# Input products of the last tiles of two PEER layers computed in the fill and kept in scratch memory

**Trace summary.** How to read it: one execution, slowest core, us unless ns; L and a number is a source line. 1 busy time by engine, 2 the same in 40 slices (tenths; PEclk the granted TensorE clock), 3 DMA queues, 4 the chain that set the end, 5 groups by cost and what they waited for, 6 DMA issues and landing times. The chain is left out here.

```text
span 2410.5 us, 76032 instructions; the slowest of 8 cores (2400.3 to 2410.5 us)
## 1 busy us (share of the span) xinstructions
PE 2144.0 (89%) x31094; PEld 1598.6 (66%) x31094; DVE 2029.8 (84%) x6565; ACT 1455.6 (60%) x2402; POOL 1286.9 (53%) x1349
## 2 busy tenths in 40 slices
PE   3379999999999999966999975699999989779997
PEld 3168888888888889933565653488888974342323
DVE  7799999999999999558889947999999847749864
ACT  3657777777777777544656534577777641026781
POOL 2487777777777777411434232887887820001110
PEclk7689999999999999987999997799999999978998
DMA  8411000000000000010000007000000000021100
GB/s 223 146 40 77 7 7 8 9 8 7 7 7 7 7 9 3 3 61 0 1 1 1 1 1 233 2 23 16 16 8 7 3 3 1 23 57 22 26 9 10
DMA packets 64882, 66.42 MB, mean 28 GB/s; under 512 B 36902, under 2 KB 57494, under 8 KB 63126
## 3 DMA queue, kind: packets, MB, share of 16 engines
q1 hardware_dynamic: 64022, 60.71, 8.5%
q10 hardware_dynamic: 512, 0.85, 0.1%
HBM read 43.57 MB, written 17.83 MB: 25 GB/s over the span
## 5 line engine op out<-in xcount | busy, mean ns | idle before, releaser
L609 POOL TENSOR_SCALAR peer0b_left<-peer0b_iota,peer0b_ixT 128x128 f16<-128x128 f16 x512 | 437.1, 871 | 58.1 <-PE peer0b_psA L737 58.1
L697 PE MATMUL peer0b_psO<-peer_yTp,peer_keyin 128*128 128x128 f16 x6144 | 388.8, 220 | 0.0
L717 PE MATMUL peer0b_psX<-peer_keyout,peer0b_GP 128*128 128x256 f16 x3072 | 376.7, 273 | 0.0
L697 PEld LDWEIGHTS peer0b_psO<-peer_yTp,peer_keyin 128*128 128x128 f16 x6144 | 356.9, 98 | 18.9
L717 PEld LDWEIGHTS peer0b_psX<-peer_keyout,peer0b_GP 128*128 128x128 f16 x3072 | 289.9, 98 | 29.0
L795 ACT ACTIVATE peer0b_psO<-peer0b_psO 128x512 f32<-128x512 f32 x256 | 149.0, 582 | 144.8 <-PE peer0b_psO L697 143.7
L609 POOL TENSOR_SCALAR peer1b_left<-peer1b_iota,peer1b_ixT 128x128 f16<-128x128 f16 x256 | 218.1, 870 | 27.3 <-PE peer1b_psA L737 27.3
L697 PE MATMUL peer1b_psO<-peer_yTp,peer_keyin 128*128 128x128 f16 x3072 | 195.7, 221 | 0.0
L717 PE MATMUL peer1b_psX<-peer_keyout,peer1b_GP 128*128 128x256 f16 x1536 | 188.1, 273 | 0.0
L697 PEld LDWEIGHTS peer1b_psO<-peer_yTp,peer_keyin 128*128 128x128 f16 x3072 | 179.8, 99 | 8.6
L2430 ACT ACTIVATE attb_pt<-attb_psE 128x512 f32<-128x512 f32 x256 | 132.5, 605 | 53.0 <-PE attb_psE L2376 52.5
(11 more groups left out here) (437 smaller groups left out, 4884.2 us busy)
## 6 DMA issues: line engine op xcount, KB each, us to landing
peer_yTp<-yT_scratch SPq DMA_DIRECT2D x48, 128.0 KB, 2.1
all_x<-in_x SPq DMA_DIRECT2D x4, 1024.0 KB, 14.3
peer0a_raw<-in_key_inT SPq DMA_DIRECT2D x16, 256.0 KB, 3.6
yT_scratch<-peer0a_yTh SPq DMA_DIRECT2D x16, 256.0 KB, 4.2
peer0b_raw_out<-in_key_out SPq DMA_DIRECT2D x16, 256.0 KB, 3.0
keys_scratch<-peer_keyin SPq DMA_DIRECT2D x2, 2048.0 KB, 8.0
keys_scratch<-peer_keyout SPq DMA_DIRECT2D x2, 2048.0 KB, 8.0
peer_keyin<-keys_scratch SPq DMA_DIRECT2D x2, 2048.0 KB, 14.7
```

The lines of the kernel that those rows point to most:

```text
L609: ins = pool.tensor_scalar(left[:, 1, n, :], iota128[:], ixT[:, v % 2, n:n + 1], None, ALU.is_equal)
L697: mm = pe.matmul(bank(t, g)[:, j * P:(j + 1) * P], keyin[:, kp, at:at + P], yTp[:, t % RT, yp, h, :], start=(j == 0 and h == 0 and n == 0) ...
L717: mm = pe.matmul(psX[:, t % 2, 0:D], GP[:, g % RING, gp, j * P:(j + 1) * P], keyout[:, kp, jj * D:(jj + 1) * D], start=(jj == 0 and n == 0 ...
```

**Timings so far.**

| what | before |
|---|---|
| median of 3 runs | 2414.49 us |
| the three runs | 2410.53, 2414.49, 2498.37 us |
| profiled execution: its own time / span of its slowest core | 2412.22 / 2410.5 us |
| spans of the 8 cores in it | 2400.3 to 2410.5 us |
| mean granted TensorE clock of the 8 cores | 0.936 to 0.943 |
| busy share: PE, DVE, ACT, POOL | 89%, 84%, 60%, 53% |
| first combine matmul of the first PEER layer, last one | 154.3, 1030.9 us |
| first combine matmul of the second PEER layer, last one | 1550.1, 1978.0 us |

**Computes.**

```
x = x + 0.5 * PEER(layernorm(x))          # 4096 tokens, D = 256
  xn = batchnorm(layernorm(x)) * gamma + beta
  q = xn @ w_q.T                            # 2 halves, 8 heads, 128
  s, i = top_k(q . keys, 8)                 # of 64 sub-keys in each half
  scores, pk = top_k(sx + sy, 8)            # of 64 pairs per head
  idx = ix * 64 + iy                        # of 4096 experts
  o = gelu(inputs . key_in[idx]) * softmax(scores)
  out = sum over heads and k of o * key_out[idx]
```

**Patch.** The last `LATE` tiles (two in the first layer, three in the second) have their expert groups computed in steps -3 to -1. Each group is then copied from PSUM to SBUF by ScalarE, stored to a scratch tensor in device memory, and loaded again late in the loop into a ring of four buffers. In the late tiles gelu, product, high and low part work on that buffer, gelu is issued one group ahead, and all low parts are made on VectorE. The transposed inputs of the late tiles lie in the `GP` buffer during the fill. In the second layer the wait for the four key loads is split into key_in and key_out.

In the first layer the pieces of key_out are split over more of the fill, into step 0, and `combine` of tile 0 waits for its own pieces alone. The third quarter of the left one-hot matrices of tile 0 and of the last tile is made on VectorE (`left_hot`). `copy_sims(…, 1)` moves from group 0 of the next step to group 5.

```diff
+            LATE = 2 if SPLIT_KEYS else 3
+            FIRST_LATE = NT - LATE
+            late_y = GP[:].rearrange("p r q n -> p (r q n)").rearrange("p (t q h n) -> p t q h n", q=2, h=DH, n=P)
...
-            SPLITS = {(1 - LEAD, 3): 3, (1 - LEAD, 4): 3, (1 - LEAD, 5): 2, (1 - LEAD, 6): 2, (1 - LEAD, 7): 2,
-                      (2 - LEAD, 3): 2, (2 - LEAD, 4): 2}
+            SPLITS = {(-4, 6): 2, (-3, 3): 2, (-3, 6): 1, (-3, 7): 2, (-2, 3): 1, (-2, 6): 1, (-2, 7): 2, (-1, 6): 1,
+                      (0, 0): 1, (0, 1): 1, (0, 2): 1, (0, 3): 1}
...
             def own_lows(t, g):
 
+                if late(t):
+                    return OURS * FIRST_LATE + late_index(t, g) + 1
                 return NG * t + g + 1 - pool_lows(t, g)
 
+            if SPLIT_KEYS:
+                LATES = {(-3, 2): 1, (-3, 3): 1, (-3, 5): 1, (-3, 6): 1, (-3, 7): 1, (-2, 1): 1, (-2, 2): 1, (-2, 5): 1,
+                         (-2, 6): 1, (-2, 7): 1, (-1, 0): 1, (-1, 1): 1, (-1, 2): 1, (-1, 4): 1, (-1, 6): 1, (-1, 7): 1}
+            else:
+                LATES = {(-3, 1): 1, (-3, 2): 2, (-3, 3): 1, (-3, 5): 1, (-3, 6): 2, (-3, 7): 2, (-2, 1): 1, (-2, 2): 2,
+                         (-2, 3): 1, (-2, 5): 1, (-2, 6): 2, (-2, 7): 2, (-1, 0): 1, (-1, 1): 1, (-1, 2): 1, (-1, 4): 1,
+                         (-1, 6): 1, (-1, 7): 1}
...
             def product_of(t, g):
 
+                if late(t):
+                    return raw_out[:, late_index(t, g) % RING, :]
...
-                            if g == 4 and has(t + 2):
+                            if g == 4 and 0 < t + 2 < NT - 1:
                                 third_lefts(t + 2)
...
+                    def store_late(k):
+
+                        sp.wait_ge(late_copied, k + 1)
+                        sp.dma_start(o_dram[k], prod[:, k % PRODS, :]).then_inc(late_stored[k % PRODS], 16)
+
+                    def load_late(k):
+
+                        if k < RING:
+                            for i in range(PRODS):
+                                sp.wait_ge(late_stored[i], 16 * len(range(i, LATE * NG, PRODS)))
+                            wait_count(sp, out_low, ODD)
+                        else:
+                            bt, bg = divmod(NG * FIRST_LATE + k - RING, NG)
+                            sp.wait_ge(low_ready, own_lows(bt, bg))
+                        sp.dma_start(raw_out[:, k % RING, :], o_dram[k]).then_inc(late_in[k % RING], 16)
...
+                        if t == FIRST_LATE - 1:
+                            for k in range(RING):
+                                load_late(k)
+                        if late(t):
+                            for g in range(NG):
+                                if late_index(t, g) + RING < LATE * NG:
+                                    load_late(late_index(t, g) + RING)
...
-                        if t == 0 and g == 0 and not SPLIT_KEYS:
-
-                            pe.wait_ge(keys_there, 16 * len(KEYS))
+                        if t == 0:
+
+                            wait_count(pe, late_copied, LATE * NG if g < BANKS else 0)
...
+                    def late_experts(k):
+
+                        lt, lg = divmod(k, NG)
+                        if lg == 0:
+                            pe.wait_ge(late_y_in, 16 * LATE)
+                        if k == 0 and not SPLIT_KEYS:
+
+                            pe.wait_ge(keyin_there, 32)
+                        wait_count(pe, late_copied, k - BANKS + 1)
+                        for j in range(JG):
+                            for h in range(DH):
+                                at = h * NE + (lg * JG + j) * P
+                                for n, (kp, yp) in enumerate(PASSES):
+                                    mm = pe.matmul(psO[:, k % BANKS, j * P:(j + 1) * P], keyin[:, kp, at:at + P],
+                                                   late_y[:, lt, yp, h, :], start=(j == 0 and h == 0 and n == 0),
+                                                   stop=False, skip_group_check=True)
+                        mm.then_inc(late_o_done, 1)
...
-                        if t == 0 and g == 0 and SPLIT_KEYS:
-
-                            pe.wait_ge(out_low, PIECES)
+                        if t == 0 and SPLIT_KEYS:
+
+                            pe.wait_ge(out_low, PIECES // NG * (g + 1))
...
-                            if has(t):
+                            if has(t) and not late(t):
                                 experts(t, g)
...
+                            for k in ahead(t, g):
+                                late_experts(k)
...
+                    def copy_late(k):
+
+                        act.wait_ge(late_o_done, k + 1)
+                        wait_count(act, late_stored[k % PRODS], 16 * (k // PRODS))
+                        act.activation(prod[:, k % PRODS, :], psO[:, k % BANKS, :], ACT.Copy
+                                       ).then_inc(late_copied, 1)
...
-                            if t == 0 and g == 0 and SPLIT_KEYS:
-
-                                act.wait_ge(out_low, PIECES)
-                            if has(t):
+                            if has(t) and not late(t):
                                 gelu(t, g)
-                            if g == 0 and has(t + 3):
-                                copy_sims(t + 3, 1)
                             if g % 2 == 1 and has(t + 1):
                                 copy_built(t + 1, g // 2)
+                            following = divmod(NG * t + g + 1, NG)
+                            if late(following[0]) and has(following[0]):
+                                gelu(*following)
...
+                            if g == 5 and has(t + 4):
+                                copy_sims(t + 4, 1)
+                            for k in ahead(t, g):
+                                if k > 0:
+                                    copy_late(k - 1)
...
                             if has(t):
                                 product(t, g)
+                            if late(t) and g > 0:
+                                low(t, g - 1)
+                            if late(t - 1) and g == 0:
+                                low(t - 1, NG - 1)
...
+                            if g == 6 and v in (0, NT - 1):
+                                left_hot(v, 2)
```

More of the change, by code:

```diff
@@ L289, in _ @@
                     for buf, which, part in () if SPLIT_KEYS else KEYS:
-                        sp.dma_start(buf[:, part, :], keys_dram[which, part]).then_inc(keys_there, 16)
+                        sp.dma_start(buf[:, part, :], keys_dram[which, part]).then_inc(keyin_there if buf is keyin else keyout_there, 16)
                     for k in range(RY):
@@ L556, in bank, with late, late_index @@
                 return psO[:, (NG * t + g) % BANKS, :]
+            def late(t):
+                return t >= FIRST_LATE
+            def late_index(t, g):
+                return NG * (t - FIRST_LATE) + g
             def pool_lows(t, g):
@@ L562, in own_lows, with by_pool, ahead @@
             def own_lows(t, g):
+                if late(t):
+                    return OURS * FIRST_LATE + late_index(t, g) + 1
                 return NG * t + g + 1 - pool_lows(t, g)
+            def by_pool(t, g):
+                return g in POOL_LOWS and not late(t)
+            if SPLIT_KEYS:
[5 more added lines that the diff above has]
+                         (-1, 6): 1, (-1, 7): 1}
+            assert sum(LATES.values()) == LATE * NG
+            def ahead(t, g):
+                first = sum(n for at, n in LATES.items() if at < (t, g))
+                return range(first, first + LATES.get((t, g), 0))
             def product_of(t, g):
+                if late(t):
+                    return raw_out[:, late_index(t, g) % RING, :]
                 return prod[:, (pool_lows(t, g) - 1) % PRODS, :] if g in POOL_LOWS else bank(t, g)
@@ L634, in _ @@
                                 sums(t + 3)
-                            if g == 3 and has(t):
+                            if g == 3 and has(t) and not late(t):
                                 low(t, 1)
@@ L639, in _ @@
                                 odd_low(t, 1)
-                            if g == 4 and has(t):
+                            if g == 4 and has(t) and not late(t):
                                 low(t, 3)
-                            if g == 4 and has(t + 2):
+                            if g == 4 and 0 < t + 2 < NT - 1:
                                 third_lefts(t + 2)
@@ L651, in load_odd @@
                         sp.dma_start(dst, odd_src(i)).then_inc(out_in[i % RING], 16)
+                    def store_late(k):
[10 more added lines that the diff above has]
+                        sp.dma_start(raw_out[:, k % RING, :], o_dram[k]).then_inc(late_in[k % RING], 16)
+                    for n in range(LATE):
+                        sp.dma_start(late_y[:, n].rearrange("p q h n -> p (q h n)"), yT_dram[FIRST_LATE + n, :, :]
+                                     ).then_inc(late_y_in, 16)
```

(46 more changed lines are left out.)

23 lines of the change are left out of this document (16 added, 7 removed).

**Predicted.** It took TensorE to bound both main loops, VectorE close behind. Late tiles saving 39 us, fills costing 19 us and other fill edits giving back 8 us made net -28 us: 2386 us, range 2362 to 2411 us.

**Effect.** The edit saved 0.72% of the run time.

| what | before | after |
|---|---|---|
| median, first measurement (21 runs each) | 2417.82 us | 2405.14 us |
| its ratio, with 95% interval | | 0.9928 (0.9903 to 0.9954) |
| median, measured again beside the experiments | 2412.63 us | 2391.42 us |
| its ratio, with 95% interval | | 0.9908 (0.9893 to 0.9923) |
| profiled execution: its own time / span of the slowest core | 2412.22 / 2410.5 us | 2412.65 / 2410.9 us |

The account below looks back on a forecast made before the run.

Parts of the forecast that it names:

- 39 us won in the late tiles: Late tiles of both main loops: taking expert groups out saves 18 us in the first layer and 21 us in the second.
- 19 us paid in the two fills: Fills of both layers: added TensorE work delays similarities and builds, costing 7 us in the first and 12 us in the second.
- 8 us won by the fill's other edits: Fills: moving one set of left matrices off GpSimd and looser key_out waits give back some 8 us in both together.
- TensorE bounds the loops, VectorE next: Both main loops: TensorE is busy for the whole steady tile of about 27 us, VectorE close behind at 26.0 us.
- VectorE would stop the shortened tiles: Late tiles: what they give back stops at VectorE, which also takes three low parts of 0.68 us per tile.
- 22, 20 and 16 us: Late tiles: the lengths expected after the change, about 22, 20 and 16 us, where 27 to 28 us stood.
- the 21 us counted for the second layer: Second layer's late tiles: the saving claimed for three tiles, 21 us.
- about 16 us: Last late tile: its length, set by the chain of load, gelu, product, high and low part, about 16 us.
- 7 and 12 us paid: Fills: the estimated cost of the added work, 7 us in the first layer and 12 us in the second.
- The way to a slower kernel: Fills: TensorE stays near half clock, moved work costs 104 us, fills grow 45 us or more, giving about 2420 us.

Follow-up runs that it names:

- run 535: Not a follow-up run: in the kernel before the change, TensorE ran 535 matmuls in the first layer's fill, against 907 with the change.

**Why the forecast held in its direction and range, and where its terms missed.**

The forecast was 2386 us, 28 us less, from three terms: 39 us won in the late tiles, 19 us paid in the two fills, 8 us won by the fill's other edits. The kernel lost 17 us of 2418 (ratio 0.9928) and, measured again, 22 us of 2413 (0.9908). The direction, "within 2%" and the range were right. The main cause is shown: the gain is TensorE work, the expert products of five tiles, taken out of the ends of two loops and put into fills where TensorE had idle time. With no product computed ahead and all else kept, the ratio is 0.9991 (0.9979 to 1.0003) and both layers end as before. In one execution of each kernel the second layer ends 23.0 us earlier (mean of eight cores): 14.5 and 16.7 us won in the last tiles, 0.1 us in the first fill, 8.3 us paid in the second. That 28 us came near these 23 is in part luck: the late tiles brought 7.8 us less than forecast and the fills cost 2.8 us less, and both errors are made of larger ones that cancel.

- **TensorE bounds the loops, VectorE next.** Right. The steady step is 28.0 us in both kernels, with TensorE busy all through. That VectorE would stop the shortened tiles is right for part of them: it is busy 16.6 of 17 us in a window over the second layer's third-last and second-last tiles, but 11.9 of the last 16.5 us and 21.9 of the first layer's last 28 us.
- **"27 to 28 us stood" where the late tiles become 22, 20 and 16 us, 39 us won.** This step failed: 31.2 us were won. The last steps of before were 25.2, 23.2 and 12.0 us, not 27 to 28: similarities and then builds had left them, and TensorE runs ahead, so that in the last 12 us it had only 72 of the last tile's 192 expert matmuls left to do, and 73 combine matmuls:

```profile
L717 PE MATMUL peer0b_psX<-peer_keyout,peer0b_GP 128*128 128x256 f16 x73 | 8.6, 273 | 0.0
L697 PE MATMUL peer0b_psO<-peer_yTp,peer_keyin 128*128 128x128 f16 x72 | 4.5, 219 | 0.0
```

Windows of 27 and 28 us with TensorE busy all through do not show where a tile ends; six starts of the instruction that closes a tile do. The new steps were over-estimated too (the second layer's last three: 20.7, 13.8 and 8.5 us on average, 43 in all, against 58), so the error in the difference is smaller than in either. The sum was also off by itself: three tiles of 27 us that become 58 us give 23 us or more, not the 21 us counted for the second layer.

- **What the estimate left out in the late tiles:** their VectorE instructions now have both tensor operands in SBUF and stall beside GpSimd, 2.41 us where 0.68 us is usual. With GpSimd's two instructions moved to VectorE in these tiles, another 2.8 and 3.2 us came off the two layers' last five steps, and the typical core was 28.1 us under that of the kernel before, instead of 24.4.
- **Gelu one group ahead** was priced only inside "about 16 us". Issued in its own group it costs 1.9 us per late tile, 8 of the typical core's 24 us in all: a third of the gain hangs on the order of one ScalarE instruction.
- **Fills: 7 and 12 us paid, 8 us won back by freeing GpSimd and the looser key waits.** The sum, 11 us, was too dear by 3 us, and its parts were wrong. The other edits alone give 0.2 and 0.8 us by the stages, 3 us by the typical core, and with the left matrices back on GpSimd the time is the same (0.9907 against 0.9908). The first fill took its 16 groups at no cost that shows over the spread of the cores (187.1 against 187.2 us; with products ahead in the first layer alone 188.5 against 187.0). The second paid 8.3 us for 24 groups. Of these, 3.5 us went away when the late inputs were loaded ahead of 4 MB of keys instead of behind them, which took away 4.0 us of waiting by TensorE; what makes the rest was not tested.
- **The way to a slower kernel, TensorE at half clock in the fills.** The opposite came. With the change the granted clock of the fills rose on core 2 from 0.67 and 0.68 to 0.97 and 0.95, so the added groups and the fill's own matmuls ran at 2.4 GHz nearly throughout. Most of it comes with the added matmuls: with no product ahead it was 0.76 and 0.71. The Trainium skill, "TensorE: Matmul & The Clock Gate", section "What's actually happening", has the low clock as the default and activity as what releases it. With these figures, the trace agrees.
- **What is left open.** In the first measurement 10 of 13 compared runs had at least one core, mostly a pair, 11 to 32 us over the typical one; measured again, one of four (10 us). With no product ahead it was none of six, with products ahead in the first layer alone two of five, in the second alone none of four. In the first measurement's trace the two late cores had a granted clock of 0.81 for stretches of the untouched recurrent block and again in the second layer's fill and first tile (about 1500 to 1600 us on core 6), and reached that tile's end 29 and 34 us behind the mean of the others, which is the whole of their delay. Thirty runs of the kernel before, beside the experiments, show no core over 8 us above the typical one; those beside the first measurement are not known core by core. Whether the denser fill makes such stretches likelier or the chip does was not settled, so 17 us and 22 us both stand as measured.

**What to carry to other kernels.**

Idle time of the bounding engine in a pipeline's fill (its first steps) can be filled with work from its drain (its last), here even by way of device memory. Price the gain from the starts of the instruction that closes each tile, not from busy shares; then ask what engine bounds the shortened tiles. When a result moves from PSUM to SBUF on its way through VectorE, look at what GpSimd does beside it, and put small loads that a stage needs first ahead of large ones on the same queue.

**What the runs showed of the hardware.**

- A VectorE product or subtraction of 128x512 elements with two SBUF operands took 0.68 us alone and up to 2.42 us beside a GpSimd tensor-tensor instruction of 128x1024 elements in fp16; with one operand in PSUM it stayed within 0.70 us beside the same instruction, which itself took 1.93 us then and 2.31 to 2.37 us in the pair shown above.
- A third level of TensorE's granted clock, 0.81, on cores 6 and 7 together while the others did not show it. The same window of the recurrent block on core 2 and core 6 of the profiled execution after the change, and one of the second layer's fill on each:

```profile
1150.00:1200.00 50.00, 48.25 (x307) 32.04 (x308) 43.97 (x49) 30.78 (x57) 19.50 (x14) 1.00 0.00 1
...
1500.00:1550.00 50.00, 44.91 (x981) 38.57 (x979) 46.07 (x224) 35.28 (x59) 31.67 (x30) 1.00 0.25 90
```

```profile
1150.00:1200.00 50.00, 48.85 (x238) 28.18 (x237) 39.43 (x38) 25.55 (x47) 17.97 (x12) 0.81 0.00 1
...
1500.00:1550.00 50.00, 49.18 (x836) 42.82 (x834) 43.84 (x251) 31.89 (x54) 12.78 (x11) 0.81 0.33 121
```

The Trainium skill, "TensorE: Matmul & The Clock Gate", section "Seeing it yourself", has a peak-current limiter at 13/16 of the clock that takes a whole die. The level agrees; here cores 4 and 5 of the same die showed no such stretch, so in this trace it held a pair and not a die.
- More matmuls came with a faster clock for a stage's other matmuls: with 384 of them added and the fill's other edits, the first fill's granted clock went from 0.67 to 0.97 on core 2 and it ran 907 matmuls in 61 us where it had run 535 in 70 us.
